# Three feed-forward inputs turned through DRAM, and two jobs' spike counts by stairs

**Profiler page.** The page is one execution under the profiler, slowest core; times in us unless marked ns, Lnnn a source line. Parts: engine busy times, 40 slices in busy tenths (PEclk is TensorE's granted clock), DMA queues, the critical chain, the costliest instruction groups (busy, mean ns, idle before and its releaser), DMA issues.

```text
span 146.4 us, 3000 instructions
## 1 busy us (share of the span) xinstructions
PE 140.7 (96%) x945; PEld 126.2 (86%) x945; DVE 129.6 (88%) x442; ACT 128.4 (88%) x255; POOL 93.7 (64%) x137
## 2 busy tenths in 40 slices
PE   7799999999999999999999999999999999999990
PEld 7599898989889899897988989889989898989880
DVE  2985378999699999999989999999989999978984
ACT  3377988999999998979999999899898997979781
POOL 1438226388798937994899899988943955371000
PEclk9999999999999999999999999999999999999999
DMA  4984000000000000000000000000000010140412
GB/s 133 257 243 138 4 2 0 0 0 7 0 0 2 2 4 0 0 0 0 4 0 2 0 0 4 0 2 0 0 4 0 15 59 17 59 128 16 143 61 83
DMA packets 10510, 5.09 MB, mean 35 GB/s; under 512 B 1152, under 2 KB 10496, under 8 KB 10496
## 3 DMA queue, kind: packets, MB, share of 16 engines
q1 hardware_dynamic: 9808, 4.53, 10.8%
q10 hardware_dynamic: 688, 0.39, 1.0%
HBM read 2.82 MB, written 2.10 MB: 34 GB/s over the span
## 4 chain that ended last, share of the span: by engine, by line
PE 62%; DVE 23%; ACT 6%; issue 3%; DMA 3%; ACTq 1%
PE work L1067 25%; PE hidden L988 7%; PE hidden L992 7%; PE hidden L989 7%; DMA proj_raw<-in_L_ffn_W_proj_dram 3%; PE work L1001 3%; DVE weight_sum L824 2%; DVE stats L638 2%; DVE pooled L848 2%; PE att_work L1098 2%; DVE x_att L818 2%; DVE stats_att L638 2%; DVE sign_sum L794 2%; ACT signs L553 2%; DVE attended L856 2%
## 5 line engine op out<-in xcount | busy, mean ns | idle before, releaser
L1067 PE MATMUL work<-proj_t,square 128*128 128x128 f32 x480 | 61.7, 276 | 0.0
L1067 PEld LDWEIGHTS work<-proj_t,square 128*128 128x128 f32 x480 | 59.2, 192 | 2.6 <-ACT square L529 0.3
L553 ACT ACTIVATE signs<-work 128x512 uint8<-128x512 f32 x63 | 35.6, 619 | 5.2 <-PE work L1067 5.2
L524 ACT ACTIVATE relu<-hidden 128x512 f32<-128x512 f32 x64 | 38.1, 626 | 0.0
L529 ACT ACTIVATE square<-relu 128x512 f32<-128x512 f32 x53 | 35.5, 670 | 0.3
L988 PE MATMUL hidden<-in_hi,fc_lo 128*128 128x512 f32 (+1 forms) x66 | 27.6, 418 | 0.0
L431 POOL TENSOR_TENSOR rstd<-var_eps,minus_half 128x4 f32<-128x4 f32 x15 | 15.3, 1023 | 16.4 <-DVE neg_mean L651 16.4
L992 PE MATMUL hidden<-in_lo,fc_hi 128*128 128x512 f32 (+1 forms) x66 | 25.7, 389 | 0.0
L989 PE MATMUL hidden<-in_hi,fc_hi 128*128 128x512 f32 (+1 forms) x66 | 25.4, 385 | 0.0
L437 POOL TENSOR_SCALAR normed<-x_second,neg_mean,rstd 128x128 f32<-128x128 f32 x32 | 16.6, 530 | 0.8
L437 POOL TENSOR_SCALAR normed_att<-x_att,neg_mean_att,rstd_att 128x128 f32<-128x128 f32 x28 | 16.1, 587 | 0.7
(11 more groups left out here) (123 smaller groups left out, 257.5 us busy)
## 6 DMA issues: line engine op xcount, KB each, us to landing
x_first<-_attn_hidden_states_dram SPq DMA_DIRECT2D x7, 256.0 KB, 4.0
out_dram<-x_out SPq DMA_DIRECT2D x7, 256.0 KB, 2.2
out_dram<-x_out SPq DMA_DIRECT2D x4, 64.0 KB, 1.5
x_first<-_attn_hidden_states_dram ACTq DMA_DIRECT2D x1, 128.0 KB, 2.8
x_first<-_attn_hidden_states_dram SPq DMA_DIRECT2D x1, 128.0 KB, 2.7
fc_raw<-in_L_ffn_W_fc_dram SPq DMA_DIRECT2D x1, 128.0 KB, 2.8
fc_raw<-in_L_ffn_W_fc_dram ACTq DMA_DIRECT2D x1, 128.0 KB, 3.2
proj_raw<-in_L_ffn_W_proj_dram SPq DMA_DIRECT2D x1, 128.0 KB, 3.8
```

Of the source, the lines that this page charges most:

```text
L524: nc.scalar.activation(relu[j.lane][:, c, :], bank_of_hidden(j, c)[:], ACT.Relu).then_inc(relu_made[j.lane], 1)
L553: nc.scalar.activation(planes[:, k, :], work[j.lane][:], func, bias=bias, scale=scale).then_inc(signs_made[j.lane], 1)
L1067: last = nc.tensor.matmul(work[j.lane][:, tokens], square[j.lane][:, c, tokens], proj_t[:, c, :], start=(c == 0 and t == 0), stop=(c == NC ...
```

**Old kernel.**

- time, median of 2 runs: 149.05 us (148.11 to 149.98)
- profiled execution: its own time: 148.24 us
- its span: 146.4 us
- busy: TensorE (PE): 140.7 us (96%)
- weight loads (PEld): 126.2 us (86%)
- VectorE (DVE): 129.6 us (88%)
- ScalarE (ACT): 128.4 us (88%)
- GpSimd (POOL): 93.7 us (64%)
- granted TensorE clock: 1.00
- chain that ended last: PE 62%, DVE 23%, ACT 6%, issue 3%, DMA 3%

**Computes.**

```
x = x + 0.5 * ffn(layernorm(x));  x = x + attn(layernorm(x));  x = x + 0.5 * ffn(layernorm(x))

ffn:  h = relu(x @ W_fc.T)**2          # 128 -> 512
      y = h @ W_proj.T                 # 512 -> 128
      five steps from mem = 0:  mem = 0.9*mem + y - (mem > 1);  spike = (mem > 1)
      result = number of spikes / 5
attn: h = layernorm(x)*gamma + beta;   keys, values = h @ Wk.T + bk, h @ Wv.T + bv
      w = exp((keys @ Wka.T + bka) / sqrt(128));   w = w / cumsum(w)
      result = cumsum(w * keys) * values
```

**Modification.** Jobs 4, 5 and 6 (`DMA_TURNED`) are no longer transposed by TensorE. Their normalised tiles are stored to a DRAM scratch as 512 x 128, and read back by four loads, each into 32 partitions, in pieces of 32 floats, so that one 32x32 block transpose of VectorE over the whole 128x512 tile finishes the turn. ScalarE makes the high part from the turned tile in SBUF at the head of the step before the job's own, and GpSimd makes the low part. Their statistics and normalisation are taken earlier (`EARLY_NORMALISE`, `ff_layer_norm`), with buffers of their own (`dma0`, `dma1`). Jobs 2 and 3 (`EARLY_PAIRS`) count by pairs, as the last two jobs do. The residuals `att` and `out` now share the tiles of `first` and `second`.

```diff
+DMA_TURNED = (4, 5, 6)
+EARLY_PAIRS = (2, 3)
+EARLY_NORMALISE = {0: (4, 5), 2: (6,)}
+BLOCK = 32
+DMA_LANES = ("dma0", "dma1")
...
             self.pool_squares, self.dve_squares, self.act_squares = (LAST_SQUARES[e] for e in ("pool", "dve", "act"))
-        self.by_pairs = i >= len(FF_JOBS) - 2
+        self.by_pairs = i >= len(FF_JOBS) - 2 or i in EARLY_PAIRS
+        self.dma_turned = i in DMA_TURNED
+        self.norm, self.norm_turn = self.lane, sum(k not in DMA_TURNED for k in range(self.lane, i, 2))
+        if self.dma_turned:
+            of_dma = DMA_TURNED.index(i)
+            self.norm, self.norm_turn = DMA_LANES[of_dma % 2], of_dma // 2
         self.is_late = i in LATE_STEP
...
-    EPS_OF = {0: LN_EPS, 1: LN_EPS, "att": LN_EPS * LN_EPS / (1.0 + LN_EPS)}
+    ATT_EPS = LN_EPS * LN_EPS / (1.0 + LN_EPS)
     ATT_GAMMA_SCALE = 1.0 / math.sqrt(1.0 + LN_EPS)
...
         LANES = (0, 1)
-        KINDS = (0, 1, "att")
+        KINDS = (0, 1, "att") + DMA_LANES
...
-        x_of = {k: [sb(f"x_{k}_{b}", [P, NT, P]) for b in range(NB)] for k in ("first", "att", "second", "out")}
+        x_of = {k: [sb(f"x_{k}_{b}", [P, NT, P]) for b in range(NB)] for k in ("first", "second")}
+        x_of["att"], x_of["out"] = x_of["first"], x_of["second"]
         NEXT = {"first": "att", "second": "out"}
...
+        assert S % BLOCK == 0 and D % BLOCK == 0
+        blocks = {k: sb(f"blocks_{k}", [P, S]) for k in DMA_LANES}
+        turned_x = {k: sb(f"turned_x_{k}", [P, S]) for k in DMA_LANES}
+        scratch = {i: nc.dram_tensor(f"scratch{i}", (S, D), F32) for i in DMA_TURNED}
...
+        normed_stored = {k: sem(f"normed_stored_{k}") for k in DMA_LANES}
+        blocks_loaded = {k: sem(f"blocks_loaded_{k}") for k in DMA_LANES}
+        blocks_turned = {k: sem(f"blocks_turned_{k}") for k in DMA_LANES}
...
                 sp.dma_start(x_of["first"][b][:], x_tiles[b]).then_inc(x_loaded[b], 16)
+            def turn_by_dma(j):
+                i, k, rows, columns = j.index, j.norm, S // BLOCK, D // BLOCK
+                sp.wait_ge(normed_made[k], NT * (j.norm_turn + 1))
+                sp.dma_start(scratch[i].rearrange("(t p) d -> p t d", p=P), normed[k][:]).then_inc(normed_stored[k], 16)
+                if j.norm_turn:
+                    sp.wait_ge(blocks_turned[k], j.norm_turn)
+                sp.wait_ge(normed_stored[k], 16 * (j.norm_turn + 1))
+                source = scratch[i].rearrange("(i r) (j c) -> j r i c", r=BLOCK, c=BLOCK)
+                for c in range(columns):
+                    sp.dma_start(blocks[k][c * BLOCK:(c + 1) * BLOCK, :].rearrange("r (i c) -> r i c", i=rows),
+                                 source[c]).then_inc(blocks_loaded[k], 16)
+            for i in DMA_TURNED:
+                turn_by_dma(FeedForward(i))
...
                 pool.wait_ge(rstd_made[kind], turn + 1)
-                if turn:
+                if turn and kind in DMA_LANES:
+                    pool.wait_ge(normed_stored[kind], 16 * turn)
+                elif turn:
                     pool.wait_ge(turned[kind], turn)
...
                 else:
-                    normalise(j.lane, j.turn, x_of[j.layer][j.batch])
+                    normalise(j.norm, j.norm_turn, x_of[j.layer][j.batch])
+            def ff_pool_lo(j):
+                pool.wait_ge(blocks_turned[j.norm], j.norm_turn + 1)
+                pool.wait_ge(hi_made[j.lane], j.turn + 1)
+                pool.wait_ge(hidden_made[j.lane], NC * j.turn)
+                nc.gpsimd.tensor_tensor(in_lo[j.lane][:], turned_x[j.norm][:], in_hi[j.lane][:].bitcast(F32),
+                                        ALU.subtract).then_inc(lo_made[j.lane], 1)
...
                 for j in feed_forward(i + 2):
-                    ff_normalise(j)
+                    if not j.dma_turned:
+                        ff_normalise(j)
+                for k in EARLY_NORMALISE.get(i, ()):
+                    ff_normalise(FeedForward(k))
+                for j in feed_forward(i + 2):
+                    if j.dma_turned:
+                        ff_pool_lo(j)
                 for b in attention(i + 2):
...
                     return
-                act.wait_ge(turned[j.lane], j.turn + 1)
+                if j.dma_turned:
+                    act.wait_ge(blocks_turned[j.norm], j.norm_turn + 1)
+                    act.wait_ge(hidden_made[j.lane], NC * j.turn)
+                    nc.scalar.activation(in_hi[j.lane][:], turned_x[j.norm][:], ACT.Copy).then_inc(hi_made[j.lane], 1)
+                    return
+                act.wait_ge(turned[j.lane], j.norm_turn + 1)
                 nc.scalar.activation(in_hi[j.lane][:], work[j.lane][:], ACT.Copy).then_inc(hi_made[j.lane], 1)
...
             for i in range(FIRST_STEP, STEPS):
+                for j in feed_forward(i + 1):
+                    if j.dma_turned:
+                        ff_hi(j)
                 for b in attention(i - 1):
...
                 for j in feed_forward(i + 1):
-                    ff_hi(j)
+                    if not j.dma_turned:
+                        ff_hi(j)
                     if j.index == 0:
...
                     dve.wait_ge(x_made["second"], j.batch + 1)
-                layer_stats(j.lane, j.turn, x_of[j.layer][j.batch])
+                layer_stats(j.norm, j.norm_turn, x_of[j.layer][j.batch])
             def ff_layer_args(j):
-                layer_args(j.lane, j.turn)
+                layer_args(j.norm, j.norm_turn)
+            def ff_layer_norm(j):
+                ff_layer_stats(j)
+                ff_layer_args(j)
+            def turn_blocks(j):
+                dve.wait_ge(blocks_loaded[j.norm], 16 * (D // BLOCK) * (j.norm_turn + 1))
+                if j.norm_turn:
+                    last = FeedForward(DMA_TURNED[DMA_TURNED.index(j.index) - len(DMA_LANES)])
+                    dve.wait_ge(lo_made[last.lane], last.turn + 1)
+                nc.vector.transpose(turned_x[j.norm][:], blocks[j.norm][:]).then_inc(blocks_turned[j.norm], 1)
...
             for kind in KINDS:
-                nc.vector.memset(moments[kind][:, :, 2:3], EPS_OF[kind]).then_inc(consts_made, 1)
+                nc.vector.memset(moments[kind][:, :, 2:3], ATT_EPS if kind == "att" else LN_EPS).then_inc(consts_made, 1)
             nc.vector.memset(ones[:, P:S], 1.0).then_inc(consts_made, 1)
...
                         other_fc_low_parts()
-                    else:
+                    elif not j.dma_turned:
                         ff_layer_stats(j)
                 if i == ATT_STEP[0]:
+                    ff_layer_stats(FeedForward(6))
                     first_attention_normalise()
...
                 for j in feed_forward(i + 1):
-                    if j.index > 0:
+                    if j.index > 0 and not j.dma_turned:
                         ff_layer_args(j)
+                if i == ATT_STEP[0]:
+                    ff_layer_args(FeedForward(6))
+                if i == 1:
+                    ff_layer_norm(FeedForward(4))
                 for b in attention(i - 1):
...
                 for j in feed_forward(i):
-                    if j.index > 0:
+                    if j.index > 0 and not j.dma_turned:
                         ff_lo(j)
+                if i == 1:
+                    ff_layer_norm(FeedForward(5))
                 for b in attention(i - 2):
...
                     attention_exp_bias()
+                for j in feed_forward(i + 2):
+                    if j.dma_turned:
+                        turn_blocks(j)
...
+                if j.dma_turned:
+                    return
                 if j.turn:
...
                 for t in range(NT):
-                    pe.wait_ge(normed_made[j.lane], NT * j.turn + t + 1)
+                    pe.wait_ge(normed_made[j.norm], NT * j.norm_turn + t + 1)
                     bank_of = first_second_half if j.index == 0 and t >= HALF_TILES else work[j.lane]
-                    last = nc.tensor.transpose(bank_of[:, t * P:(t + 1) * P], normed[j.lane][:, t, :], ident[:])
+                    last = nc.tensor.transpose(bank_of[:, t * P:(t + 1) * P], normed[j.norm][:, t, :], ident[:])
                     if j.index == 0 and t == HALF_TILES - 1:
...
                         turn_proj(range(0, NC // 2))
-                last.then_inc(turned[j.lane], 1)
+                last.then_inc(turned[j.norm], 1)
...
                     pe.wait_ge(proj_ready, 1)
+                if j.dma_turned and c == 0:
+                    pe.wait_ge(signs_made[j.lane], j.before(lambda other: other.sign_parts))
                 if j.is_last:
...
                         wait_square(j, 0)
```

**Forecast.** TensorE was taken to bound the kernel where the change acts, with VectorE and ScalarE as full; 1.3 us from twelve transposes and perhaps 0.4 us of small stalls took 149.05 us to 147.4 us, range 145.7 to 149.7 us.

**Effect.** Run time went up by 0.94%.

| | before | changed |
|---|---|---|
| median | 148.55 us (34 runs) | 150.06 us (35 runs) |
| ratio | 1 | 1.0094, 95% interval 1.0071 to 1.0116 |
| profiled execution: its own time, span | 148.24, 146.4 us | 151.99, 150.2 us |
| busy: TensorE, VectorE, ScalarE, GpSimd | 140.7, 129.6, 128.4, 93.7 us | 142.4, 132.4, 127.1, 99.5 us |
| TensorE instructions | 945 | 933 |

The kernel became 1.5 us slower. The profiled execution of the changed kernel is one of its slower ones, 1.9 us above its median. Its first product of job 0 starts 1.4 us later than before and its step 0 is 0.8 us longer; another kernel of this study with the same program there (the high part one place earlier) started that product at 7.26 us and had no such step.

What follows compares the result with a forecast made beforehand.

Steps and rivals of the forecast that it cites:

- 0.4 us of small stalls: Added to the 1.3 us of TensorE transposes: perhaps 0.4 us of small stalls would be saved as well.
- TensorE bounds the stretch, and four transposes are 0.44 us: Jobs 4 to 6: TensorE, busy 8.00 of 8 us, loses four transposes each, 3 x 0.44 = 1.3 us.
- GpSimd gains 3 x 1.3 us beside its slack: Low part of jobs 4 to 6: GpSimd takes three in_lo of 1.3 us each, which its slack was to absorb.
- The neighbours are relieved by more than TensorE is: Full stretch: VectorE and ScalarE (2.3 us of sign passes saved) lose more work than TensorE, so its 1.3 us comes through.
- ahead of need: Statistics of jobs 4 and 5 (0.76 us and small followers) leave VectorE's full stretch for step 1, about 3 us early.
- about even: Jobs 2 and 3: swapping four narrow additions for two wide ones leaves VectorE's time about the same.
- The scratch's way, 5 to 7 us, in time: Store and four loads in 128-byte pieces take 5 to 7 us, inside the two steps of 7 to 10 us given.
- blocks land late, 152.5 us: End of step 2: VectorE waits for job 4's blocks, TensorE waits 3 to 5 us; slower by over 2%: 0.13.

**Why the prediction was wrong.**

The prediction was 147.4 us (145.7 to 149.7 us) from 149.05 us, 1.3 us saved by twelve transposes less on TensorE and 0.4 us of small stalls; the kernel went from 148.55 to 150.06 us, 1.5 us slower and outside the range.

**Main cause.** GpSimd makes the low part of three jobs, 1.3 to 1.75 us each, in the middle of the fullest stretch. While that instruction, with its two SBUF inputs, ran, no VectorE instruction with two SBUF inputs that had begun behind it finished: a pair addition took 1.59 us instead of 0.68, two additions to x 1.09 and 1.07 instead of 0.68, together 0.91 + 0.41 + 0.39 = 1.7 us of VectorE. The attention's tiles, which GpSimd normalises behind it, came later too. With a quarter of the low part made and the rest left out, the kernel took 148.83 us: 1.23 of the 1.51 us lost were back, and the three stretched instructions were at 0.77, 0.68 and 0.68 us. What came back lay in steps 3 and 4, where the first two are; step 5, with the third, stayed at 9.73 us. The low part isn't a cause by itself: with the low part whole and the spikes of jobs 2 and 3 counted by narrow additions again, the kernel took 149.08 us, 1.0 us less, though two additions to x were still stretched, to 1.14 and 1.12 us. The Trainium skill, "SBUF — State Buffer", section "Who interferes with whom", states that a VectorE instruction with two SBUF inputs contends with a GpSimd instruction that reads SBUF. For the low part the trace agrees, since the 1.59 us addition began at 35.89 and ended 0.55 us after GpSimd's instruction ended at 36.93 us; GpSimd's normalisations read SBUF too, and additions to x over them took 0.68 to 0.83 us, so not every such instruction held VectorE up.

- **TensorE bounds the stretch, and four transposes are 0.44 us.** The twelve transposes did go. But TensorE was full only because VectorE, ScalarE and GpSimd just kept up. In the changed kernel its weight loads waited 3.3 us between 25 and 75 us against 0.8 us before, 2.5 us more, which is most of the 1.3 us not collected and the 1.5 us lost. The 0.4 us of small stalls that the sum added to the gain had no row behind it, and the stalls grew instead.
- **"GpSimd gains 3 x 1.3 us beside its slack."** This step failed. The price of one instruction was right (1.30 us twice, 1.75 us once), and it had slack, 4.2 to 7.6 us busy in windows of 8 us. What was left out is that this instruction doesn't run beside VectorE's work: VectorE's additions with two SBUF inputs waited it out, 1.7 us in all.
- **"The neighbours are relieved by more than TensorE is."** This failed as well, and for a second reason: VectorE's work was summed over the stretch and not by its place. What left for good (three `in_lo` of 0.68 us, one narrow addition of each job) stood behind `weight_key`, VectorE's product of attention keys and weights. In step 3 VectorE waits there anyway: it idled 1.33 us ahead of `in_lo` before and idles 1.40 us ahead of the attention's low part now. Ahead of the `in_lo` of jobs 5 and 6 it didn't idle. What came (the block transposes of 0.68 us, estimated at 0.7 us, and two wide additions of 0.66 to 0.68 us instead of three narrow ones of 0.3 us) stands ahead of `weight_key`, on which the next attention transposes wait. In starts of instructions in step 4, a block transpose adds 0.61 us there and the additions 0.58 us, and the statistics that moved out gave 1.18 us: even, and no relief. In that step VectorE took 5.44 us from the addition to x to `weight_key` before and 5.85 us in the changed kernel, all of the difference being the stretched addition.
- **Statistics moved "ahead of need".** The prediction counted those of jobs 4 and 5. Those of job 6 moved as well, to the place ahead of the first attention block's normalisation, and it put nothing for them: step 2 became 0.45 us longer.
- **Pairs "about even".** Alone they were: with the turn undone the kernel took 148.65 us. Together with the turn they cost 1.0 us (149.08 us with the pairs undone). The second wide addition of job 2 fell just where GpSimd's low part lay, but the 0.66 us that step 4 gave back came where job 3's wide additions weren't stretched and stood ahead of `weight_key`. How the 1.0 us divide between the two isn't shown.
- **The scratch's way, 5 to 7 us, in time.** Right for two of the three: from the issue of the store to the landing of the last load it took 6.2 us for job 4, 6.5 us for job 5 and 8.2 us for job 6, whose store alone took 4.3 us. All were inside the two steps, and nothing waited for them.
- **The slower side, "blocks land late, 152.5 us".** The blocks didn't, though job 4's landed only 0.7 us before VectorE turned them at 28.62 us. The low part on GpSimd was named there as a thing that comes late; it was never late for TensorE, but in the way of others.
- **One place at a time didn't mend it.** With the blocks turned behind `weight_key` the kernel took 149.80 us, as the transposes then waited 1.1 us for GpSimd's normalised tiles. With the high part one place earlier on ScalarE it took 149.86 us. With that, the quarter of the low part and the statistics of job 6 moved behind the first attention block's normalisation it took 148.98 us: step 2 was healed and steps 3 and 4 paid for it.

What stays open: how the 1.23 us divide between VectorE held up and GpSimd's queue; why step 5 is 0.41 us longer than before, of which the high part's place gave back 0.17 us; and whether the low part on VectorE would bring the 1.3 us through, which wasn't tried.

**What to carry to other kernels.**

Where three engines are all busy for 8.00 of 8 us in a stretch, taking 1.3 us from the fullest gains only what the loop through the others lets pass: sum the work between the waits, ahead of and behind the instruction that the next stage needs, not over the stretch. Before an elementwise instruction with two SBUF inputs is put on GpSimd, look at which VectorE instructions with two SBUF inputs will lie beside it, and count their overlap as VectorE time. When a step is mended by moving work, add up the steps behind it as well.

**What the runs showed of the hardware.**

- Behind a 128x512 GpSimd instruction with two SBUF inputs, a VectorE instruction with two SBUF inputs ended only after it. Additions to x over `in_lo` took 1.07 to 1.14 us in four kernels, each ending 0.55 us after it, and an integer addition of usually 0.29 us took 1.14 us over `guess_share`. It isn't every GpSimd instruction: additions to x that lay over a normalisation (one tensor input) took 0.68 to 0.83 us, and one that lay wholly inside GpSimd's `rstd`, the reciprocal deviations (two inputs, but 128x4), took 0.69 us. VectorE instructions with one input in PSUM weren't stretched: 0.70 us for the product into `share_bank` inside `in_lo`. It goes the other way too: GpSimd's `in_lo` took 1.75 us instead of 1.30 where VectorE had begun one just ahead (the first pair addition, 35.13 to 35.79 us).
- A VectorE transpose of 32x32 blocks over 128x512 f32 takes 0.68 to 0.70 us, as its subtraction into `in_lo` of the same shape does (0.68 us). The Trainium skill, "VectorE: DVE Perf Modes", section "The three transpose paths", says that VectorE can only turn 32x32 blocks each in its place; the four loads that put the blocks in order are the rest of the turn here.
- 256 KB read from DRAM in pieces of 128 bytes by four DMAs landed 2.3 us (median) after each issue, between 23.9 and 43.5 us with all engines at work, and the granted clock of TensorE stayed at 1.00.
